# Softmax of a sparse attention block at full width instead of in two halves, with new instruction orders

**Trace summary.** The page is one execution under the profiler, slowest core; times in us unless marked ns, Lnnn a source line. Parts: engine busy times, 40 slices in busy tenths (PEclk is TensorE's granted clock), DMA queues, the critical chain, the costliest instruction groups (busy, mean ns, idle before and its releaser), DMA issues.

```text
span 311.7 us, 6646 instructions
## 1 busy us (share of the span) xinstructions
PE 289.0 (93%) x2213; PEld 225.5 (72%) x2213; DVE 272.1 (87%) x743; ACT 218.8 (70%) x610; POOL 224.2 (72%) x330
## 2 busy tenths in 40 slices
PE   7789999899998999899989999899989999999980
PEld 7456796488857795688749785789658884898770
DVE  5895999989998999989998999899998989697165
ACT  1341725986889679985898678966998578829870
POOL 5363595489966998499857997599839995484631
PEclk9999999999999999999999999999999999999996
DMA  6120030000130003100310013000110011000003
GB/s 168 72 99 1 2 135 3 0 1 2 74 130 0 4 7 130 67 0 0 135 67 0 0 67 124 11 0 0 67 67 0 0 67 67 2 0 2 2 1 135
DMA packets 7218, 13.33 MB, mean 43 GB/s; under 512 B 1312, under 2 KB 2080, under 8 KB 7200
## 3 DMA queue, kind: packets, MB, share of 16 engines
q1 hardware_dynamic: 5216, 8.85, 8.1%
q10 hardware_dynamic: 1984, 4.26, 3.7%
HBM read 4.72 MB, written 4.19 MB: 29 GB/s over the span
## 4 chain that ended last, share of the span: by engine, by line
PE 57%; ACT 29%; DVE 5%; POOL 4%; issue 2%; DMA 1%; DVEq 0%; POOLq 0%; ACTq 0%
PE at_ps L1029 21%; ACT yn L845 5%; ACT xn L854 5%; PE xk_ps L991 5%; ACT xn L767 4%; PE ff_ps L1085 4%; PE q_ps L997 4%; PE sc_ps L1022 4%; ACT un L767 3%; ACT prob L801 3%; PE at_ps L968 3%; PE xk_ps L1002 3%; POOL ln_rstd L401 3%; PE xk_ps L986 2%; PE at_ps L1054 2%; DVE x L642 2%
## 5 line engine op out<-in xcount | busy, mean ns | idle before, releaser
L241 POOL TENSOR_TENSOR pv<-probT,v_sb 128x512 f32<-128x512 f32 (+3 forms) x118 | 98.1, 873 | 6.0 <-ACT probT L805 5.8
L591 DVE SCALAR_TENSOR_TENSOR qk<-q_ps,b_col,k_sb 128x256 f32<-128x256 f32 (+6 forms) x178 | 95.0, 609 | 2.3 <-PE q_ps L997 0.8
L1029 PEld LDWEIGHTS at_ps<-ident,pv 128*128 128x128 f32 x640 | 72.5, 141 | 18.2 <-issue 14.2
L1029 PE MATMUL at_ps<-ident,pv 128*128 128x128 f32 x640 | 79.3, 273 | 0.1
L231 DVE TENSOR_TENSOR pv<-sc_ps,v_sb 128x512 f32<-128x512 f32 (+3 forms) x74 | 43.2, 647 | 0.0
L393 POOL TENSOR_TENSOR ln_rstd<-ln_var,minus_half 128x4 f32<-128x4 f32 x16 | 16.1, 1009 | 33.2 <-ACT xn L854 33.2
L1013 PE MATMUL sc_ps<-qk,head_sum 128*32 128x512 f32 (+1 forms) x384 | 37.8, 526 | 0.0
L420 POOL TENSOR_TENSOR prob<-prob,inv 128x640 f32<-128x640 f32 x16 | 20.5, 1291 | 16.1 <-DVE inv L611 16.1
L854 ACT ACTIVATE xn<-x,negm_c 128x128 f32<-128x128 f32 x64 | 24.9, 391 | 6.9 <-DVE x L642 6.9
L330 POOL TENSOR_TENSOR ln_rstd<-ln_veps,minus_half 128x4 f32<-128x4 f32 (+1 forms) x23 | 27.7, 1204 | 1.8
L845 ACT ACTIVATE yn<-at_ps,eps_share 128x128 f32<-128x128 f32 x64 | 22.6, 364 | 8.8 <-PE at_ps L1054 8.8
(11 more groups left out here) (116 smaller groups left out, 605.2 us busy)
## 6 DMA issues: line engine op xcount, KB each, us to landing
x_sb<-in_L_attn_x SPq DMA_DIRECT2D x16, 256.0 KB, 3.0
x_res<-x_sb ACTq DMA_DIRECT2D x8, 512.0 KB, 2.9
out<-o_sb SPq DMA_DIRECT2D x7, 512.0 KB, 2.8
out<-o_sb SPq DMA_DIRECT2D x2, 256.0 KB, 2.3
w_qkv<-in_L_attn_W_qkv SPq DMA_DIRECT2D x1, 192.0 KB, 4.5
w_proj<-in_L_attn_W_proj SPq DMA_DIRECT2D x1, 64.0 KB, 4.8
bp_all<-in_L_attn_b_proj ACTq DMA_DIRECT2D x1, 64.0 KB, 5.6
w_ffn<-in_L_ffn_W_r SPq DMA_DIRECT2D x1, 64.0 KB, 4.5
```

The source lines that it names most:

```text
L241: last = nc.gpsimd.tensor_tensor(pv[s][:, n, js:js + blocks, :].rearrange("p j (h d) -> p (j h) d", d=DH), probT[s][:, w, jt * H:(jt + blo ...
L591: last = nc.vector.scalar_tensor_tensor(qk[s][:, n, jt, pt], source[:, jt, pt], b_col[:, 0:1], k_sb[s][:, js, ps], ALU.add, ALU.mult)
L1029: done = nc.tensor.matmul(at_ps[s][:, jt, :], pv[s][:, m, js, :], ident2[:, P - a:2 * P - a], start=opens and jt == 0, stop=closes and jt ...
```

**Old kernel.**

| what | value |
|---|---|
| time, median of 3 | 313.36 us |
| the profiled execution | 313.47 us, span 311.7 us |
| PE busy | 289.0 us (93%) |
| VectorE (DVE) busy | 272.1 us (87%) |
| ScalarE (ACT) busy | 218.8 us (70%) |
| GpSimd (POOL) busy | 224.2 us (72%) |
| chain that ended last | PE 57%, ACT 29%, DVE 5%, POOL 4% |
| mean granted TensorE clock | 0.992 |

**Reference program.**

```
def _L0_attn_ref(x, W_qkv, b_qkv, W_proj, b_proj):
    ...
    qkv = (x @ W_qkv + b_qkv).reshape(B, T, 3, H, Dh)
    ...
    attn = jnp.einsum('bhtd,bhsd->bhts', q, k) * scale
    mask = fenwick_mask(T)
    attn = jnp.where(mask[None, None], attn, -jnp.inf)
    attn = jax.nn.softmax(attn, axis=-1)
    out = jnp.einsum('bhts,bhsd->bhtd', attn, v)
    ...
    return out @ W_proj + b_proj

def _reference_tuple_inner(x, W_r, W_k, W_v, mu_r, mu_k):
    x_prev = jnp.concatenate([jnp.zeros((B, 1, C), x.dtype), x[:, :-1, :]], axis=1)
    xr = mu_r * x + (1.0 - mu_r) * x_prev
    xk = mu_k * x + (1.0 - mu_k) * x_prev
    r = jax.nn.sigmoid(jnp.einsum('btc,dc->btd', xr, W_r))
    k = jnp.einsum('btc,dc->btd', xk, W_k)
    k_act = jnp.square(jax.nn.relu(k))
    out = r * jnp.einsum('btc,dc->btd', k_act, W_v)
...
x = x + _layernorm(_L0_attn_ref(_layernorm(x), ...))
x = x + _layernorm(_L0_ffn_ref(_layernorm(x), ...))
```

**Patch.** The softmax's helpers lose their half index and go over all 128 columns at once: eight VectorE instructions per pair become four, two exponentials and two normalizations become one each. On VectorE the statistics of the next x stand between the subtraction and the sum. The lists of all four engines are put into another order, in `begin`, `slot` and `end`. The diff, cut to its core:

```diff
-HALVES = [slice(0, P // 2), slice(P // 2, P)]
+WIDTH = slice(0, P)
...
-            def subtract_max(pair, h):
+            def subtract_max(pair):
                 dve.wait_ge(scores_ready, pairs(pair))
-                nc.vector.tensor_reduce(mx[:, HALVES[h]], sc_ps[:, 0:NO, HALVES[h]].rearrange("p o t -> p t o"), AX.X, ALU.max)\
+                nc.vector.tensor_reduce(mx[:, WIDTH], sc_ps[:, 0:NO, WIDTH].rearrange("p o t -> p t o"), AX.X, ALU.max)\
                   .then_inc(max_ready, 1)
...
             def slot(f, b, c):                 # VectorE
-                score_products(b, 0, 2)
-                score_products(b, 0, 0)
                 statistics_x(f, 0)
                 residual1(c, 0)
                 score_products(b, 1, 2)
+                score_products(b, 1, 1)
                 score_products(b, 1, 0)
-                score_products(b, 1, 1)
                 residual1(c, 1)
-                subtract_max(b, 0)
-                subtract_max(b, 1)
-                invert_sum(b, 0)
-                invert_sum(b, 1)
+                subtract_max(b)
                 statistics_x(f, 1)
+                invert_sum(b)
                 gate(c, 0)
+                statistics_u(c, 0)
+                value_products(b, 0, 0)
                 mix(c)
                 value_products(b, 0, 1)
-                value_products(b, 0, 0)
+                value_products(b, 1, 0)
                 value_products(b, 1, 1)
-                statistics_u(c, 0)
-                value_products(b, 1, 0)
+                score_products(f, 0, 1)
+                score_products(f, 0, 2)
+                score_products(f, 0, 0)
                 gate(c, 1)
                 statistics_u(c, 1)
-                score_products(f, 0, 1)
...
             def slot(f, b, c):                 # ScalarE
+                relu_squared(c, 0)
+                normalize_x1(c, 1)
                 gate_tanh(c, 0)
                 transposed_x1(c, 1)
+                scaled_x1(c)
                 transposed_probabilities(b, 0)
+                transposed_probabilities(b, 1)
                 normalize_x(f, 0)
...
-                exponentials(f, 0)
+                exponentials(f)
                 values(f, 1)
-                exponentials(f, 1)
-                normalize_x1(b, 1)
-                relu_squared(b, 0)
-                scaled_x1(b)
...
             def slot(f, b, c):                 # GpSimd
-                coef3(c, 1)
-                coef2(c, 1)
-                normalize_probabilities(b, 0)
-                normalize_probabilities(b, 1)
+                normalize_probabilities(b)
                 coef1(f)
...
                 residual2(c, 0)
+                coef3(b, 1)
+                coef2(b, 1)
                 residual2(c, 1)
...
             def begin():                       # TensorE
...
                 pe.wait_ge(k_ready, nth(first, 1))
                 values(first, 0)
-                keep_clock(free, 5)
                 pe.wait_ge(pool_const, 7)
+                scores(first, 0, 1, 1)
                 scores(first, 0, 2, 0)
                 scores(first, 0, 0, 3)
-                scores(first, 0, 1, 1)
+                keep_clock(free, 7)
+                scores(first, 1, 2, 3)
+                scores(first, 1, 0, 1)
+                scores(first, 1, 1, 0, final=True)
+                transpose_ffn_weights()
+                keep_clock(free, 6)
                 pe.wait_ge(v_ready, nth(first, 0))
                 values(first, 1)
-                scores(first, 1, 0, 1)
-                scores(first, 1, 2, 3)
-                scores(first, 1, 1, 0, final=True)
-                keep_clock(free, 25)
+                keep_clock(free, 21)
...
             def slot(f, b, c):                 # TensorE
+                scores(b, 0, 2, 2)
+                scores(b, 1, 1, 2)
+                scores(b, 1, 2, 1)
+                scores(b, 1, 0, 3, final=True)
                 pe.wait_ge(k_ready, nth(b, 1))
                 values(b, 1)
                 transpose_x1(c, 0)
                 ffn_keys(c, 0)
                 pe.wait_ge(v_ready, nth(b, 1))
                 ffn_gate(c, 0)
+                ffn_values(c, 0)
                 transpose_x1(c, 1)
-                ffn_values(c, 0)
                 transpose_probabilities(b)
                 pe.wait_ge(th_ready, nth(c, 0))
                 ffn_gate(c, 1)
+                add_from_dve(b, 0, 0, 1, opens=True)
...
```

More of the change, by code:

```diff
@@ L199, in count @@
             return (2 * q + par) * each + rank
-        def halves(pair, h):
-            q, par = pair
-            return q * 4 + (2 * par + h + 1)
         first = (0, 0)
@@ L362, in begin @@
                 coef1(second)
-                normalize_probabilities(first, 0)
-                normalize_probabilities(first, 1)
+                normalize_probabilities(first)
                 value_products(first, 0, 5)
+                value_products(first, 0, 2)
+                value_products(first, 0, 4)
+                value_products(first, 0, 1)
                 value_products(first, 0, 3)
-                value_products(first, 0, 1)
-                value_products(first, 0, 4)
-                value_products(first, 0, 2)
                 value_products(first, 0, 0)
-                value_products(first, 1, 5)
[L372 to L377, removed]
+                value_products(first, 1, 3)
+                value_products(first, 1, 1)
+                value_products(first, 1, 4)
+                value_products(first, 1, 0)
+                coef3(first, 0)
+                value_products(first, 1, 2)
+                value_products(first, 1, 5)
                 coef2(first, 0)
+                coef3(first, 1)
+                coef2(first, 1)
             def first_score_products(s, chunk):
@@ L415, in last_scale4, with normalize_probabilities @@
                 scale("ln4", nth(eighth, s), slice(s, s + 1), mv["ln4"][:, s:s + 1, :, 1], eps4_col).then_inc(coef_ready["ln4"], 1)
[L417 to L421, removed]
+            def normalize_probabilities(pair):
+                pool.wait_ge(inv_ready, pairs(pair))
+                nc.gpsimd.tensor_tensor(prob[:, WIDTH, :], prob[:, WIDTH, :],
+                                        inv[:, WIDTH].unsqueeze(2).broadcast_to([P, P, NO]), ALU.mult)\
                   .then_inc(prob_ready, 1)
@@ L544, in begin @@
                 score_products(first, 1, 2, steps=2)
+                statistics_x(second, 0)
                 statistics_x(second, 1)
[L546 to L549, removed]
+                subtract_max(first)
+                invert_sum(first)
                 prepare_bias_rows()
@@ L552, in begin @@
                 value_products(first, 0, 0)
+                value_products(first, 1, 1)
+                score_products(second, 0, 2)
+                score_products(second, 0, 1)
                 value_products(first, 1, 0)
-                value_products(first, 1, 1)
-                score_products(second, 0, 1)
+                score_products(second, 0, 0)
             def stats(n, pair, s, src):
@@ L594, in score_products, with invert_sum @@
                 last.then_inc(qk_ready[s], steps)
-            def subtract_max(pair, h):
+            def subtract_max(pair):
                 dve.wait_ge(scores_ready, pairs(pair))
-                nc.vector.tensor_reduce(mx[:, HALVES[h]], sc_ps[:, 0:NO, HALVES[h]].rearrange("p o t -> p t o"), AX.X, ALU.max)\
+                nc.vector.tensor_reduce(mx[:, WIDTH], sc_ps[:, 0:NO, WIDTH].rearrange("p o t -> p t o"), AX.X, ALU.max)\
                   .then_inc(max_ready, 1)
-                dve.wait_ge(max_ready, halves(pair, h))
-                nc.vector.tensor_tensor(prob[:, HALVES[h], :], sc_ps[:, 0:NO, HALVES[h]].rearrange("p o t -> p t o"),
-                                        mx[:, HALVES[h]].unsqueeze(2).broadcast_to([P, P // 2, NO]), ALU.subtract)\
+                dve.wait_ge(max_ready, pairs(pair))
+                nc.vector.tensor_tensor(prob[:, WIDTH, :], sc_ps[:, 0:NO, WIDTH].rearrange("p o t -> p t o"),
+                                        mx[:, WIDTH].unsqueeze(2).broadcast_to([P, P, NO]), ALU.subtract)\
                   .then_inc(shifted, 1)
-            def invert_sum(pair, h):
-                dve.wait_ge(exp_ready, halves(pair, h))
-                nc.vector.tensor_reduce(total[:, HALVES[h]], prob[:, HALVES[h], :], AX.X, ALU.add)\
+            def invert_sum(pair):
+                dve.wait_ge(exp_ready, pairs(pair))
+                nc.vector.tensor_reduce(total[:, WIDTH], prob[:, WIDTH, :], AX.X, ALU.add)\
                   .then_inc(sum_ready, 1)
-                dve.wait_ge(sum_ready, halves(pair, h))
-                nc.vector.reciprocal(inv[:, HALVES[h]], total[:, HALVES[h]]).then_inc(inv_ready, 1)
+                dve.wait_ge(sum_ready, pairs(pair))
+                nc.vector.reciprocal(inv[:, WIDTH], total[:, WIDTH]).then_inc(inv_ready, 1)
             def value_products(pair, s, n):
@@ L712, in end @@
```

(158 more changed lines are left out.)

63 lines of the change are left out of this document (26 added, 37 removed).

**Forecast.** VectorE was taken to bound the steady step. Six steps at plus 2.4 to 5.4 us, fill minus 1.6 and end plus 0.7 gave plus 1.5 to 4.5 us: 316.0 us, range 310.0 to 319.0.

**Effect.** New time over old: 1.0623, so slower.

The changed kernel takes 332.83 us (332.82 to 333.06) against 313.36 us: a ratio of 1.0623, 95% interval 1.0605 to 1.0642. It is slower, as forecast, but by 19.5 us where 2.6 were forecast, and outside the range.

The account below looks back on a forecast made before the run.

Parts of the forecast that it names:

- VectorE sets the pace: In a steady step, VectorE was taken as the limit: busy 32.20 of 34.13 us, its one real wait 1.02 us.
- The sum of a step: Per steady step: minus 0.3, plus 1.1 to 1.9, less about 0.4, given as plus 0.4 to 0.9 us.
- The saving on VectorE: In each step's softmax, four full-width instructions replace eight half-width ones taking 5.8 us, saving 0.3 us of fixed cost.
- The first value product: On VectorE in a step, it begins 4.1 to 5.0 us after the reciprocal, before 3.73; VectorE idles 2.1 to 2.9 us.
- That the step loses VectorE's wait of 1.02 us: In a steady step, VectorE's 1.02 us wait for the gate goes, since the values product now stands earlier.
- That the new order may close about 0.4 us of small waits: In each steady step, the new instruction order may close small waits, taking about 0.4 us off.
- The fill: Before the steady steps, VectorE starts near 24.0 us, not 27.57; the longer softmax takes back about 2: minus 1.6 us.
- The end: After the steady steps, the last pair's longer chain costs about 0.7 us.
- The strongest counter-case: Longer softmax absorbed, steps 0.3 us shorter each, fill gains all 3.6 us: about 308.5 us; faster was given 0.32.

**Why the direction was right and the size wrong.**

The main cause: at full width the softmax no longer runs on three engines at once, so the normalized probabilities are ready 2.07 us later after the first maximum (9.29 us instead of 7.22). TensorE's transposes of them start 1.58 us later, and nothing behind has slack to make that up. The full width alone, put into the kernel before, took 329.35 us, 15.9 us more; the changed kernel with halves put back took 320.98 us, 11.85 of its 19.5 us less. The part of the overlap from the sum on is about half of it: with only sum, reciprocal and normalization in halves, the full-width version of the kernel before fell from 329.35 to 320.99 us. In that run most of the rest went through ScalarE, whose full-width exponential started later: the feed-forward product ahead of the transposes, which needs ScalarE's results, began 0.76 us later, and TensorE did not wait for the normalization.

The second cause is the new order around mix, the three VectorE instructions that blend each position of the feed-forward input with the position before it. TensorE needs their result, and the changed kernel computes it only behind VectorE's first product of probabilities and values, where it takes 1.85 us instead of 1.0. Mix ahead of that product alone won 3.9 us. The effects don't add: with the halves back as well, moving mix won nothing (321.75 against 320.98 us), since TensorE then waited 1.13 us for the first value product; with TensorE's addition of that product moved behind the matmul that uses mix too, the time was 316.93 us. The 3.6 us that remain to 313.36 us were not taken apart.

Step by step:

- **"VectorE sets the pace" was the step that failed.** VectorE was busy in 32.20 of 34.13 us of a step, and the prediction added up its work and its idle time. But TensorE was busy in 32.99 us of the same step and in all 26.40 us from the transposes to the next maximum, and the chain that ended last was 57% TensorE and 5% VectorE. What counted was how much later the softmax lets the other engines go on. With the full width alone put into the kernel before, the normalization ended 2.07 us later and the step grew by 2.06 us: 1.57 us because TensorE's transposes began later, and most of the other 0.5 us because GpSimd computes the coefficients of the next x behind the normalization, for which ScalarE, and TensorE behind it, then waited. In the changed kernel the transposes came 1.58 us later, and the stretch behind them grew by another 0.99 us (27.39 instead of 26.40): 2.57 us in the step measured, 2.77 us in the mean, where 0.4 to 0.9 had been summed.
- **The sum of a step** was also added up wrongly: minus 0.3, plus 1.9, less 0.4 is 1.2 us at its top, not 0.9. That is still less than half of 2.77 us.
- **The saving on VectorE** was forecast at 0.3 us per step. Four instructions take 5.42 us (three times 1.49, and 0.95) instead of the 5.84 us that eight took: 0.4 us. It bought nothing, since the chain through GpSimd was longer by more.
- **The first value product** was forecast 4.1 to 5.0 us behind the reciprocal, and came 4.27 us behind it; VectorE's idle time ahead of it, 1.18 + 1.04 = 2.22 us, lay in the forecast 2.1 to 2.9. The statistics of x did cover the exponential in the steps: the sum began with no wait. This part held, but it was priced against VectorE's account.
- **That the step loses VectorE's wait of 1.02 us**, because TensorE now computes the feed-forward values earlier, was wrong: at the same place VectorE waited 1.18 us for ScalarE's tanh instead.
- **That the new order may close about 0.4 us of small waits** was wrong in sign. VectorE got a wait of 0.81 us for the queries, and mix grew by 0.85 us; TensorE waited 0.58 us for mix.
- **The fill**, forecast at minus 1.6 us, lost 1.04 us up to the second softmax. The first maximum came at 24.95 us, not 24.0, and the sum then waited 2.82 us for the exponential. ScalarE had been waiting 8.45 us for the second values product and then did the weights' copies before the exponential, which began at 29.44 us. This wait of ScalarE is read from the trace; no run isolates it. The full width had its part: with the halves put back, the second softmax began at 57.73 us instead of 59.11, against 58.07 in the kernel before.
- **The end** was forecast at plus 0.7 us and lost 1.72 us. Nearly all of it is the full width: with the halves put back, the end took 48.65 us, against 48.53 in the kernel before.
- **The strongest counter-case**, that the longer softmax would be absorbed by the score products done ahead, did not happen: the steps grew by 2.77 us each, and with the halves put back they fell by 1.47 us (36.96 to 35.49), so the full width was not absorbed.

**What to carry to other kernels.**

Two halves that follow each other through three engines are a pipeline; merging them saves fixed costs of 0.4 us per pass here and gives up 2.07 us of overlap. Before pricing a merge by the busiest engine, find what the next engine waits for and whether its list behind that point has any gap: here TensorE's had none in 26.40 us, and probabilities that were ready 2.07 us later made a step 2.06 us longer. And a filler belongs into a gap only if no other engine waits for what the filler makes.

**What the hardware showed that was not expected.**

Mix reads two tensors in SBUF, and it slows beside GpSimd's products: its three instructions took 1.0 us in the kernel before, 1.85 us in the changed one, 2.99 us in the kernel before with mix late, and 0.99 us again in the changed kernel when they were moved ahead of the products (1.36 us with the halves back as well, where the products began while mix ran). VectorE's value products, which read one operand from PSUM, did not slow: 679 ns for 128x512 in the mean, 676 ns before, and none over 693 ns in either kernel. In the changed kernel's fill, one small subtraction shows it most plainly. VectorE, and GpSimd's normalization at the same time:

```profile
33.37 2.50 DVE L506 TENSOR_TENSOR bp_rest<-bp_c,bp_part 128x128 f32<-128x128 f32 x1
...
36.17 0.29 DVE L510 TENSOR_TENSOR bp_rest<-bp_rest,bp_part 128x128 f32<-128x128 f32 x1
```

```profile
33.34 2.39 POOL L416 TENSOR_TENSOR prob<-prob,inv 128x1280 f32<-128x1280 f32 x1 [6.50 <-DVE inv L603]
```

An instruction of the same shape takes 0.29 us alone and 2.50 us when it starts 0.03 us after the normalization, and it ends 0.14 us after it. The Trainium skill, page "SBUF — State Buffer", section "Who interferes with whom", states that a VectorE instruction with two SBUF inputs contends with a GpSimd instruction that reads SBUF, and that the order of issue decides which of the two is blocked. The trace agrees, and the later one waited for the other's end: 33.37 + 2.50 = 35.87 us against the normalization's end at 35.73 us. So a wider GpSimd instruction also means a longer block: before, with the normalization in halves, the same subtraction took 1.30 us, and again it ended 0.14 us after the normalization.
